# Value matrix of the four-head attention made inside the eight experts, channel attention's tail reordered, unread products moved in two attentions

**Trace summary.** The page is one execution under the profiler, slowest core; times in us unless marked ns, Lnnn a source line. Parts: engine busy times, 40 slices in busy tenths (PEclk is TensorE's granted clock), DMA queues, the critical chain, the costliest instruction groups (busy, mean ns, idle before and its releaser), DMA issues. The chain is left out here.

```text
span 921.0 us, 19874 instructions
## 1 busy us (share of the span) xinstructions
PE 808.4 (88%) x8099; PEld 432.8 (47%) x8099; DVE 644.0 (70%) x1724; ACT 370.6 (40%) x642; POOL 231.7 (25%) x292
## 2 busy tenths in 40 slices
PE   0896879979999887998788979999999999978997
PEld 0566757755544345774365433333333334434443
DVE  3988548877896468998775874656566456757665
ACT  0213354444663342323544614555554333344443
POOL 1900003223546213440150131113132424210000
PEclk9898989998999999999986978999999998997999
DMA  8500030000000001000000000000000000000000
GB/s 284 159 1 2 1 96 3 3 2 2 1 1 2 1 2 49 1 2 1 1 2 1 1 1 1 1 1 1 2 1 2 1 1 1 2 1 1 7 7 13
DMA packets 11494, 15.28 MB, mean 17 GB/s; under 512 B 8390, under 2 KB 9446, under 8 KB 10406
## 3 DMA queue, kind: packets, MB, share of 16 engines
q1 hardware_dynamic: 9984, 12.91, 4.5%
q10 hardware_dynamic: 1418, 1.09, 0.5%
HBM read 13.47 MB, written 0.52 MB: 15 GB/s over the span
## 5 line engine op out<-in xcount | busy, mean ns | idle before, releaser
L1000 DVE TENSOR_REDUCE mx<-PS 128x2 f32<-128x1024 f32 (+3 forms) x96 | 102.4, 1088 | 71.1 <-PE PS L775 59.4
L941 ACT ACTIVATE arena<-PS 128x1024 f32<-128x1024 f32 (+3 forms) x96 | 85.8, 917 | 122.2 <-PE PS L816 109.0
L807 PE MATMUL PS<-arena 32*128 32x512 f32 (+3 forms) x384 | 90.8, 611 | 7.4 <-ACT arena L927 2.7
L775 PE MATMUL PS<-arena 32*128 32x512 f32 (+3 forms) x384 | 90.6, 640 | 4.4 <-DVE arena L983 3.8
L832 PE MATMUL PS<-arena 128*64 128x512 f32 (+3 forms) x384 | 92.3, 565 | 0.4 <-DVE arena L1059 0.4
L1542 ACT ACTIVATE arena<-PS,f_b_sb 128x512 f32<-128x512 f32 x96 | 61.2, 684 | 38.5 <-PE PS L1473 35.0
L1570 DVE TENSOR_TENSOR arena<-arena,PS 128x512 f32<-128x512 f32 x96 | 61.6, 683 | 15.5 <-PE PS L1484 15.5
L1473 PE MATMUL PS<-XT,late 64*64 64x512 f32 x384 | 61.5, 606 | 2.9 <-issue 1.5
L1504 PE MATMUL PS<-arena,late 64*64 64x512 f32 x384 | 58.1, 596 | 0.0
L1104 POOL TENSOR_TENSOR H<-H,arena 128x256 f32<-128x256 f32 x32 | 23.5, 736 | 116.9 <-DVE arena L1034 114.5
L807 PEld LDWEIGHTS PS<-arena 32*128 32x128 f32 x384 | 27.6, 189 | 53.0 <-issue 32.2
(11 more groups left out here) (480 smaller groups left out, 1724.0 us busy)
## 6 DMA issues: line engine op xcount, KB each, us to landing
arena<-in_rel SPq DMA_DIRECT2D x4, 1024.0 KB, 11.8
late<-in_edges SPq DMA_DIRECT2D x2, 1024.0 KB, 11.7
arena<-in_adj SPq DMA_DIRECT2D x1, 1024.0 KB, 6.6
late<-in_w_f_w SPq DMA_DIRECT2D x2, 512.0 KB, 3.9
Cc<-in_consts SPq DMA_DIRECT2D x1, 916.0 KB
arena<-in_ids ACTq DMA_DIRECT2D x1, 800.0 KB
late<-in_w_f_w SPq DMA_DIRECT2D x2, 340.0 KB, 3.7
late<-in_w_f_w SPq DMA_DIRECT2D x4, 128.0 KB, 2.8
```

Of the source, the lines that this page charges most:

```text
L775: ins = nc.tensor.matmul(PS[:, a + j, keys(g, c)], QT[h, g % 3, c * P:(c + 1) * P], KT[h, g % 3, keys(g, c)], start=True, stop=not late(g) ...
L807: ins = nc.tensor.matmul(PS[:, a + j, queries(g, c)], KT[h, g % 3, c * P:(c + 1) * P], QT[h, g % 3, queries(g, c)], start=not less_first, ...
L941: nc.scalar.activation(PT[:, s % 2, p, :, queries(g, c)], PS[:, a:a + 2, queries(g, c)], ACT.Exp, scale=of(g).scale).then_inc(exp_done.sem, 1)
L1000: v.reduce_max(mx[:, g % 2, c, 2 * p:2 * p + 2], PS[:, a:a + 2, keys(g, c)], axis=AX.X).then_inc(max_done.sem, 1)
```

**Timings so far.**

| what | value |
|---|---|
| time, median of 3 runs | 918.92 us (918.06 to 924.89) |
| profiled execution, its own time | 922.85 us |
| its span in the profile | 921.0 us |
| granted TensorE clock, mean of the span | 0.947 |
| PE busy | 808.4 us (88%) |
| DVE busy | 644.0 us (70%) |
| ACT busy | 370.6 us (40%) |
| POOL busy | 231.7 us (25%) |
| granted clock and PE busy, 292 to 301 us (start of the two-head attention) | 1.00, 8.81 us |
| the same, 301 to 308 us | 1.00, 5.75 us |
| the same, 470 to 482 us (norms of the channel attention) | 0.98, 9.31 us |
| the same, 482 to 493 us (its tail) | 0.50, 9.97 us |
| the same, 530 to 540 us (end of the eight experts) | 0.97, 5.57 us |
| the same, 540 to 551 us (first row products of four heads) | 0.50, 10.67 us |
| the same, 551 to 562 us | 0.81, 9.85 us |
| the same, 562 to 572 us | 0.76, 8.89 us |
| the same, 572 to 580 us | 1.00, 8.00 us |

**Reference program.**

```python
# layer 1: two-head-at-a-time softmax attention, after the 16 experts of layer 0
def _L1_attn_ref(x, Wq, Wk, Wv):
    q = einsum('bnd,ed->bne', x, Wq); k = einsum('bnd,ed->bne', x, Wk); v = einsum('bnd,ed->bne', x, Wv)
    att = softmax(einsum('bqd,bkd->bqk', q, k), axis=-1) * 64 ** -0.5
    return einsum('bqk,bkv->bqv', att, v)

# layer 2: attention over channels (16 heads of 4 channels), then 8 experts
def _L2_attn_ref(x, W_qkv, b_qkv, kln_w, kln_b, vln_w, vln_b, W_proj, b_proj):
    qkv = (einsum('bnc,oc->bno', x, W_qkv) + b_qkv)        # split into q, k, v of 4 channels a head
    k, v = layernorm(k, kln_w, kln_b), layernorm(v, vln_w, vln_b)
    kv = einsum('bhnd,bhne->bhde', k, v) / HW
    ret = einsum('bhnd,bhde->bhne', q, kv) + x
    return gelu(einsum('bnc,oc->bno', ret, W_proj) + b_proj) + x

# layer 3: softmax attention of 8 heads in groups of four, after the 8 experts of layer 2
def _L3_attn_ref(x, Q, K, VO):
    q = einsum('btd,hrd->bhtr', x, Q); k = einsum('bud,hrd->bhur', x, K)
    attn = softmax(einsum('bhtr,bhur->bhtu', q, k) / 8, axis=-1)
    return einsum('bhtd,hde->bte', einsum('bhtu,bud->bhtd', attn, x), VO)
```

**Change tried.** The value matrix of the four-head attention is cleared and given its column of ones behind the eighth tile of the eight experts, and its copy out of PSUM stands in VectorE's queue before the last tiles of the experts are added, not behind them. In the same attention, four unread products stand before the row products and one behind each pair of them, and the eight before the transposes of the maxima are gone. In the two-head attention the two unread products behind each row product are gone. In the channel attention, from the first `met` on, TensorE no longer waits for the steps of the norms; the masks come one place sooner in VectorE's queue, the copies of the mixing weights sooner in ScalarE's, the last quarter's heads take another bank, and there are more unread products.

```diff
--- before.py
+++ after.py
@@ -377,7 +377,6 @@
                 unread(4, a=7)
                 for s in range(TB):
                     rows(s)
-                    unread(2, a=7)
                 first, later = new_in(1)
                 entered.turn(eng, first, slot(("N", first, 0)))
                 unread(6, a=7)
@@ -854,11 +853,13 @@
                 turn(0)
                 before["last_turn"]()
                 proj(0)
+                unread(4, a=7)
                 for s in range(TB):
-                    rows(s)
+                    for p in range(NPAIR):
+                        row_products(s, p)
+                        unread(1, a=7)
                 proj(1)
                 eng.wait_ge(out_added.sem, before["out_added"])
-                unread(8)
                 maxima(0)
                 rows(TB)
                 eng.wait_ge(vo_ready.sem, at(vo_ready, 2))
@@ -973,16 +974,11 @@
             @block.vector
             def _(eng):
                 v = nc.vector
-                v.memset(VO[:], 0.0).then_inc(vo_ready.sem, 1)
-                eng.wait_ge(vo_ready.sem, at(vo_ready, 0))
-                v.tensor_scalar(VO[:, :, D:D + 1].rearrange("p a b -> p (a b)"), C["last"].to_broadcast([P, 4]), 1.0, None, ALU.mult).then_inc(vo_ready.sem, 1)
 
                 def values_turned(x, a, i):
                     nv = x.vo_src.shape[-1] // D // 2
                     eng.wait_ge(vo_turned.sem, at(vo_turned, i))
                     v.tensor_copy(VO[:, 0:nv, 0:D], PS[:, a, 0:nv * D].rearrange("p (n d) -> p n d", d=D)).then_inc(vo_ready.sem, 1)
-
-                values_turned(first, bank(("V", 0, 0)), 0)
 
                 def turned_pairs(g):
                     for k in range(2):
@@ -3244,7 +3240,7 @@
     l2_summed = Signal(ctx, nc, "l2_summed")
 
     KV_PREPARED = 18
-    MET_AT, MASK_AT, MIX_AT = (3, 2), (4, 2), (3, 3)
+    MET_AT, MASK_AT, NEXT_MASK_AT = (3, 2), (4, 2), (3, 3)
 
     def kv_weights(eng):
         v = nc.gpsimd
@@ -3277,7 +3273,7 @@
         gained = lambda eng, q: eng.wait_ge(kv_affine[q].sem, 2)
         MET, MIXING = 6, 7
         kv_bank = lambda q: 2 * (q % (B - 1))
-        head_bank = lambda q: (2, 4, 0, 0)[q]
+        head_bank = lambda q: (2, 4, 0, 2)[q]
         head_at = lambda q, c: (q == B - 1) * P + c * D
         tiles_of = lambda q, r: [q * TB + 2 * c + r for c in range(2)]
         with nc.Block() as block:
@@ -3334,16 +3330,16 @@
                 def heads(q):
                     eng.wait_ge(mix_out.sem, q + 1)
                     if q == B - 1:
-                        eng.wait_ge(bias_added.sem, q)
+                        eng.wait_ge(bias_added.sem, 1)
                     for c in range(2):
                         for r in range(2):
                             a = head_at(q, c)
                             ins = nc.tensor.matmul(PS[:, head_bank(q) + r, a:a + D], QC[half(r), q, c * P:(c + 1) * P], MB[half(r), q, :], start=False, stop=True, skip_group_check=True)
                     ins.then_inc(heads_mixed.sem, 1)
 
-                def unread(n):
+                def unread(n, a=MET):
                     for _ in range(n):
-                        nc.tensor.matmul(PS[:, MET, :], identh[:], bc(identh[:], 1, TB), start=True, stop=True, skip_group_check=True)
+                        nc.tensor.matmul(PS[:, a, :], identh[:], bc(identh[:], 1, TB), start=True, stop=True, skip_group_check=True)
 
                 for q in range(B - 1):
                     kv(q)
@@ -3361,24 +3357,24 @@
                         eng.wait_ge(q_out.sem, 1)
                     eng.wait_ge(kv_steps[q].sem, k + 1)
                     if (k, q) == MET_AT:
-                        met(0)
-                    elif (k, q) == MIX_AT:
-                        mixing(0)
-                        unread(1)
-                        met(1)
-                        heads(0)
-                    elif schedule.index((k, q)) < schedule.index(MET_AT):
-                        unread(2)
+                        break
+                    unread(2)
+                met(0)
+                eng.wait_ge(q_out.sem, 2)
+                unread(4, MIXING)
+                mixing(0)
+                met(1)
+                heads(0)
                 mixing(1)
-                unread(2)
+                unread(4)
                 met(2)
                 heads(1)
                 mixing(2)
-                unread(1)
+                unread(3)
                 met(3)
                 heads(2)
                 mixing(3)
-                unread(1)
+                unread(2)
                 heads(3)
 
             @block.scalar
@@ -3407,10 +3403,10 @@
 
                 mixing_out(0)
                 mixing_out(1)
+                mixing_out(2)
                 gelu(0)
-                mixing_out(2)
+                mixing_out(3)
                 gelu(1)
-                mixing_out(3)
                 gelu(2)
                 gelu(3)
 
@@ -3471,17 +3467,18 @@
                     step(k, q)
                     if (k, q) == MASK_AT:
                         masked_(0)
+                    if (k, q) == NEXT_MASK_AT:
+                        masked_(1)
                 q = B - 1
                 z = KVC[:, quarter(q)]
                 eng.wait_ge(kv_steps[q].sem, LAST)
                 v.tensor_tensor(z, z, bc(gkv, 1, TB), ALU.mult).then_inc(kv_affine[q].sem, 1)
-                masked_(1)
+                masked_(2)
                 eng.wait_ge(kv_affine[q].sem, 1)
                 v.tensor_tensor(z, z, bc(tkv, 1, TB), ALU.add).then_inc(kv_affine[q].sem, 1)
                 biased(0)
-                masked_(2)
+                masked_(3)
                 biased(1)
-                masked_(3)
                 biased(2)
                 biased(3)
                 eng.wait_ge(skip_added.sem, 1)
@@ -3490,10 +3487,22 @@
 
     def l2_ffn(after, to_causal):
         then = {}
+        turned, ready = vo_turned.count, vo_ready.count
+
+        def values_begun(eng, n):
+            if n == 8:
+                nc.vector.memset(VO[:], 0.0).then_inc(vo_ready.sem, 1)
+                eng.wait_ge(vo_ready.sem, ready + 1)
+                nc.vector.tensor_scalar(VO[:, :, D:D + 1].rearrange("p a b -> p (a b)"), C["last"].to_broadcast([P, 4]), 1.0, None, ALU.mult).then_inc(vo_ready.sem, 1)
+
+        def values_turned(eng):
+            eng.wait_ge(vo_turned.sem, turned + 1)
+            nc.vector.tensor_copy(VO[:, :, 0:D], PS[:, 0, 0:4 * D].rearrange("p (n d) -> p n d", d=D)).then_inc(vo_ready.sem, 1)
+
         with nc.Block() as block:
             entry([Norm(H, X, plus=(H, H, X))], turned=XT2[:], proj=[(w("f2_router"), 8, L16[:, :, 0:8], None)], gates=(8, None), block=block, then=then)
             experts(8, 4, lambda g: w("f2_w1")[:, g // 2 * P:(g // 2 + 1) * P], lambda g: w("f2_w2")[:, g * D:(g + 1) * D],
-                    ACT.Gelu, lambda g, m: picked(2 * g + m, D), H, H, b1=lambda g: w("f2_b1")[:, g:g + 1], b2=b2h[:, 2], block=block, entered=then, after=after, keeps_turn=True)
+                    ACT.Gelu, lambda g, m: picked(2 * g + m, D), H, H, b1=lambda g: w("f2_b1")[:, g:g + 1], b2=b2h[:, 2], block=block, entered=then, after=after, keeps_turn=True, between=values_begun, values=values_turned)
             l3_attn(after, to_causal, block, then)
 
 
```

**Predicted.** VectorE's eight row maxima were to bound the four-head start, and TensorE's clock to decide the tail. From 918.9 us, less 4.9 (four heads) and 3.2 (tail), plus 0.7 (two heads), came 911.5 us, range 906 to 917 us.

**Outcome.** The edit hardly moved the run time (-0.43%).

Over 20 executions of each kernel the time went from 923.36 us (918.06 to 926.89) to 919.24 us (912.67 to 925.59). The ratio is 0.9957 with a 95% interval of 0.9939 to 0.9976: 4.0 us faster, between 2.2 and 5.6 us. The three executions that were known beforehand had a median of 918.92 us, which lies at the lower end of the twenty. The executions of one kernel differ with TensorE's clock: the fastest one after the change (912.67 us) had a mean granted clock of 0.955, the slowest (925.59 us) 0.941, and time and clock correlate at -0.91 over the twenty.

A forecast was written before the change was run, and what follows sets the result against it.

The forecast's parts named there:

- The tail: Channel attention's tail: dropped wait and sooner masks end it near 489.5, not 493.4, at full clock; mean gain 3.2 us.
- The four-head start: Four-head attention's start: early value-matrix copy, sooner first maximum and no eight unread products before the transposes save 4.9 us.
- The two-head start: Two-head attention before the last tiles' turn: removing unread products gains nothing; longer TensorE idle may lower the clock, 0.7 us lost.
- The way to the other side: Clock falls in all three places: 3.4 of 4.9 us lost, tail gains nothing, two-head start loses 3 us; 920.5 us.

**Why the prediction was right in its direction and too large in its size.**

The forecast was 911.5 us from 918.92 us, 7.4 us faster; measured were 4.0 us (2.2 to 5.6), from 923.36 to 919.24 us, and the time lies above the stated 906 to 917 us. Of the 7.7 us by which the level was missed, 4.4 us are the starting point: the median of the three times known beforehand (918.06 to 924.89 us, median 918.92) lay at the lower end of twenty. The other 3.3 us are the sum, 7.4 us against 4.1 us by the medians.

**Main cause.** The kernel is faster mainly because TensorE no longer stands idle for 2.25 us in the channel attention's tail and does its products there at full clock. With the channel attention's edits alone the tail took 15.84 us instead of 20.22 us. Of the 4.38 us, 1.02 us are the first mixing product that comes sooner, and 3.36 us the rest of the tail, where TensorE had no idle time of 0.2 us or more before and its products take 0.68 us and not 1.12 us because the granted clock is 1.00 and not 0.50. The tail took 15.8 us in all four profiled kernels that have this part, and 20.2 us in all four that have not. In two of the four that have it the clock fell at the start of the following experts instead and took 1.8 us back; in the other two that stretch was as long as before.

The timing with this part alone, 1.6 us faster (3.7 faster to 0.6 slower), is less than the stretch shows. Added to the kernel that already has the four-head part, it took the gain from 0.9 to 6.4 us, 5.4 us more (about 2 to 9 us, worked out from the two intervals). So the 4.4 us are shown for the stretch, and for the whole only within these bounds.

**The tail, forecast at 3.2 us as the mean of a gain at full clock and none at half clock.** At full clock the forecast had the tail end 3.9 us sooner, near the 4.4 us measured, so its mechanism was right. The 3.2 us were too low by 1.2 us because half clock was counted in, and in all four profiled kernels with these edits the tail ran at full clock. Four unread products now fill the gap in front of the first mixing product, which is the likely reason; it is not shown, as no kernel leaves them out and keeps the earlier masks and the dropped waits.

This fits the Trainium skill, TensorE: Matmul & The Clock Gate, section "What's actually happening", by which the array runs at half clock unless it is kept busy; here the tail ran at 0.50 with the gap and at 1.00 without it.

**The four-head start, forecast at 4.9 us.** This is the step that failed. The forecast was right that the copy of the value matrix held the row products: with it made inside the experts, they start 3.6 us behind the copy of the first turned tiles and not 6.3 us. With the value matrix alone moved, and every unread product where it was, the copy of the transposed maxima came 17.3 us behind that of the first turned tiles, against 20.8 us before and 17.4 us in the changed kernel: in this stretch the moved unread products gave nothing. The forecast was wrong in the next step, that eight maxima of 1.15 us each would run back to back with an unread product behind each pair of row products. The maxima came 1.38 us apart, and VectorE waited 0.15 us for TensorE ahead of each. Two pairs of row products without anything between them take 1.14 us together, since the four heads lie on four groups of 32 rows; one pair alone takes 1.13 us. A full-width unread product between two pairs keeps them apart. With only the eight unread products between the pairs taken out of the changed kernel the maxima took 1.14 us each and the copy of the transposed maxima came 15.89 us behind the first tiles' copy and not 17.41 us. That is the whole of the forecast 4.9 us; with them the start was 3.4 us shorter than before, not 4.9 us.

The Trainium skill tells the same of small products in TensorE: Matmul & The Clock Gate, section "The mechanism" of the part on packing small matmuls: tiles on different row groups overlap. The trace agrees: eight instructions in 1.14 us, four alone in 1.13 us.

Behind the copy the forecast assumed that all was kept. In the changed kernel the clock was at 0.51 for some 10 us just where column products, exponentials and mixes begin, and 1.4 of the 3.4 us went back; with the four-head part alone it was at 0.52 for 7 us, as in the kernel before, and nothing went back. In the kernel before most of the low clock lay under the row products, where VectorE set the pace. It cost 1.5 us all the same, as it reached the projections and unread products behind them (2.08 us and 2.30 us): with the channel attention's edits alone the clock had risen by then (1.13 us and 1.90 us), and the same start took 19.3 us and not 20.8 us. So up to 1.5 us of the 3.4 us hang on where the low clock lay in one trace. What remains of the 4.9 us is 1.9 us in the changed kernel's trace and 3.4 us in that of the part alone.

**The two-head start, forecast as a loss of 0.7 us.** Right in its mechanism: the eight unread products covered nothing on the path, the GpSimd chain released the last tiles' turn at the same distance as before, and without them TensorE was idle for 3.49 us (forecast 2.6 us, with 0.21 us for each unread product; without them the queue was 2.63 us shorter, 0.33 us each), whereupon the clock fell. The term was too small: a chance was charged where the fall came in all three profiled kernels that lack these products, and it cost 1.25 us each time. With this part alone the kernel was 2.9 us slower (0.4 to 5.4 us); with only this part taken out of the change it was 6.4 us faster than before (4.1 to 8.8 us) instead of 4.0 us, where the intervals overlap.

**The sum.** By stretches the changed kernel's trace gives -4.4 (tail), -1.9 (four heads) and +1.2 (two heads), 5.1 us, inside the measured 2.2 to 5.6 us. The forecast had 4.9 + 3.2 - 0.7 = 7.4 us: 3.0 us too much in the four-head start and 0.5 us too little loss in the two-head one, against 1.2 us too little in the tail. The other 2.8 us between the two traces (1.02 us at the start, 1.74 us at the end) lie where the change has no instruction. How much low clock behind the tail and behind the transposed maxima takes back on average stays open, as one profile of each kernel does not tell. The timings of the parts do not add up either: alone the channel attention's edits gave 1.6 us, the four-head ones 0.9 us, and the two-head one cost 2.9 us, which makes 0.4 us slower, against 4.0 us faster together. With an interval of 2 us or more to either side of each, that difference lies at the edge of the noise, and its cause is open.

**The way to the other side** was a low clock in the tail, under the row products and at the two-head start, for 920.5 us. It failed in two of them, as the tail and the row products ran at full clock. The row products lost their pace even so: it priced an unread product as showing behind a maximum only at low clock, and 1.38 us were measured at full clock.

**What to carry to other kernels.**

Before an unread product is put between real ones, look whether these overlap on separate row groups: it then costs the overlap as well as its own time, and where another engine sets the pace a half clock may cost nothing. Unread products can pay in a gap right before a stretch that TensorE bounds, even when they cover no work on the path, as the eight ahead of the two-head attention's last turn did (1.25 us); for those ahead of the tail's mixing this is likely and not shown alone. Where executions of one kernel differ by more than the change is worth, take more than three before a level is forecast, and judge a part by its own stretch in several traces: a start that no edit touched moved by 1.5 us with the place of the low clock.

**What the runs showed of the hardware that was not expected.**

With the eight unread products between the pairs taken out, the granted clock was at 0.50 in 536 to 546 us, though TensorE was busy for 5.32 of the 6 us before, with the last unread products and then row products on 32 rows, and stayed busy for 9.41 of the 10 us. With the unread products between them it stayed at 1.00 through the row products.

The time of a kernel whose instructions are all the same varied from 912.67 to 925.59 us over twenty executions, and its mean granted clock with it (correlation -0.91). The falls in places that no part of the change touches differ between the profiled kernels too: a clock of 0.51 in 779 to 793 us was there with the tail's part alone and absent at that place in the kernel before, and took 4.3 us, as much as the tail's gain.
